# Two graph layers on one core: strip matmuls of edge attributes and gathered rows, one tile at a time

## The chip, the cores and the metric

The kernel runs on one core of a Trainium2 chip. The metric is the device time of one execution in microseconds; the kernel before takes 1001.64 us, the median of three runs (1001.34 to 1003.04).

## The reference

A graph of 6250 nodes with 128 features and 206,250 edges that are sorted by destination goes through two layers. The first is a graph convolution: normalise each row, apply a linear layer and a batch norm, scale by the inverse root of the degree, sum over the edges into the destinations. The second sums 128 edge attributes of each edge into its destination and runs a small MLP on the node rows, the sums and one global row.

```python
h = relu(layernorm(x))
H = batchnorm(h @ W.T + b) * gamma + beta
dinv = rsqrt(1 + segment_sum(ones, dst, N))
out = segment_sum(H[src] * (dinv[src] * dinv[dst])[:, None], dst, N) + H * (dinv * dinv)[:, None]
x = x + relu(out)
h = relu(layernorm(x))
agg = segment_sum(edge_attr, dst, N)
z = relu(concatenate([h, agg, u[zeros]], 1) @ W1 + b1)
x = x + relu(z @ W2 + b2) @ W3 + b3
```

## The kernel before

There are four stages: a setup (loads, degrees, the linear layer), the table of scaled rows H * dinv (kept in SBUF as `table_sb`, 49 blocks of 128 rows in two parts, and written to DRAM), the edge loop, and the MLP. The edge loop is what the change is about.

**The edge loop.** The edges are cut into three thirds (r = 0, 1, 2), and the loop takes S = 27 steps. In step s each third gives one chunk: 4 groups of 5 tiles of 128 edges, so 20 tiles. The tile loop is written out in full, and each engine has its own program, held together by semaphores. A step does the following:

- *Counted tiles* (thirds 0 and 2, d = 2s and 2s + 1, 20 tiles each). VectorE makes the one-hot operands `lo_hot` and `key_hot` for four tiles at a time, a quad (`make_quad`, L871 and L876). TensorE multiplies them into counts (`build`, L975). ScalarE saves the counts of two tiles, a pair (`save_pair`, L821). When all ten pairs of d are saved, TensorE multiplies the counts by the 49 blocks of the table (`multiply`, L990): these 49 matmuls are placed behind the builds 4 to 19 of the next d, three (once four) behind each build. `FIRST_PART = 4` keeps builds 0 to 3 bare.
- *Row tiles* (third 1). GpSimd gathers 128 rows of the table for each tile by an indirect DMA (L809), 20 in a step. TensorE sums them with a one-hot `rows_hot` (`sum_rows`, L1024).
- *Attribute tiles* (all three thirds). SyncE loads the attributes of one group, 320 KB, at a time into a ring (L800). TensorE sums them with a one-hot `attr_hot` or `rows_hot` (`sum_chunk`, L1010). VectorE makes the one-hots (`make_hot`, L885).
- *Placing*. The sums of a chunk lie in `ps_sums`. ScalarE saves them (`save_sums`, L840), TensorE places them (`place_sums` L1038, `place_product` L1047) and VectorE adds the result to the accumulator `acc` (`add`, L926).

**A set of strips.** A one-hot of a chunk is only 32 slots wide, so the matmuls of `sum_rows` and `sum_chunk` use 32 of the 128 columns of the array: group g writes partitions 32g to 32g + 31. Four matmuls, one for each group, of the same tile t are called a *set* here. They are f32, and the profile records each twice: a set is x8 in a row, and a whole chunk (5 sets) is x40.

**The order on TensorE** is fixed by the loop at the end of its program: ten quads b = 0 to 9 in a step, each with four builds and their multiplies, and behind the quad what is due. `SUM_AT, ROWS_AT = (2, 5, 8), (1, 3, 4, 6, 8)` puts the three chunks of attributes, five sets in a row, behind quads 2, 5 and 8, and one set of rows behind quads 1, 3, 4, 6 and 8. On VectorE `make_rows_hot` and `make_attr_hot` of the step stand behind quad 0, ahead of quad 1:

```python
if b == 0:
    make_rows_hot(s)
    make_attr_hot(3 * s)
    if s >= 1:
        join(2 * s - 2)
```

The rings: `ATTRS = 6` groups of attributes, five tiles of four gathered blocks (`gathered`, one place for each t), two quads of one-hots, two pairs of counts in PSUM. The weights of the MLP (`w1_sb`, `w2_sb`, `w3_sb`) are loaded in the setup.

Of the kernel before, what the change touches and what calls it, by code (L numbers as in the profile page):

```python
# [11 lines left out]
ALU = mybir.AluOpType  # L12
# [19 lines left out]
def gnn_kernel(nc, x, src, dst, edge_attr, w_gcn, b_gcn, gamma, beta, u, w1, b1, w2, b2, w3, b3, out):  # L32
# [19 lines left out]
    def width(c):  # L52
        return min(BC, NB - c * BC)
# [7 lines left out]
    with ExitStack() as ctx:  # L61
# [20 lines left out]
        mean = sb("mean", [P, NB])  # L82
        var = sb("var", [P, NB])
        rstd = sb("rstd", [P, NB])
        shift = sb("shift", [P, NB])
# [19 lines left out]
        w1_sb = sb("w1_sb", [P, 3, P])  # L105
        w2_sb = sb("w2_sb", [P, P])
        w3_sb = sb("w3_sb", [P, P])
# [5 lines left out]
        def layer_norm_stats(v, link, stats, var_ready, root_ready, norm_ready):  # L113
# [86 lines left out]
        with ExitStack() as scope:  # L200
# [9 lines left out]
            stats = sb("stats", [P, NB, 6], scope=scope)  # L210
            bstats = sb("bstats", [P, CHUNKS, 6], scope=scope)
# [29 lines left out]
             w_turned, wg_ready, b1u_done, stats_done, h_ready, h_turned, ht_ready, lin_ready, lin_saved,  # L241
# [3 lines left out]
                "w_turned wg_ready b1u_done stats_done h_ready h_turned ht_ready lin_ready lin_saved "  # L245
                "bn_ok".split())
            W_LOADS = 10
# [5 lines left out]
            with nc.Block() as block:  # L253
                @block.sync
                def _(sp):
# [19 lines left out]
                    sp.dma_start(w1_sb[:], w1.rearrange("(k p) n -> p k n", p=P)).then_inc(w_in, 16)  # L275
                    sp.dma_start(w2_sb[:], w2).then_inc(w_in, 16)
                    sp.dma_start(w3_sb[:], w3).then_inc(w_in, 16)
# [33 lines left out]
                def _(v):  # L311
# [76 lines left out]
                    layer_norm_stats(v, link, stats, var_ok, root_ok, norm_ok)  # L388
# [41 lines left out]
                    v.wait_ge(b1u_done, 1)  # L430
                    v.tensor_tensor(b1u[:], ps_small[:, 448:449], B1, ALU.add)
# [42 lines left out]
                def _(pe):  # L474
# [48 lines left out]
                    pe.matmul(ps_small[:, 448:449], w1_sb[:, 2, :], U, start=True, stop=True).then_inc(b1u_done, 1)  # L523
# [66 lines left out]
        with ExitStack() as scope:  # L590
# [7 lines left out]
            with nc.Block() as block:  # L598
# [80 lines left out]
        ATTRS = 6  # L679
# [4 lines left out]
                for q in range(FIRST_PART, CT)}  # L684
        PLACES = ("rows", "dense0", "attr0", "attr2", "dense1")
        SUM_AT, ROWS_AT = (2, 5, 8), (1, 3, 4, 6, 8)
# [18 lines left out]
        with ExitStack() as scope:  # L705
# [12 lines left out]
            gathered = sb("gathered", [P, GT, CG, P], scope=scope)  # L718
# [9 lines left out]
            gather_in = [sem(f"gather_in{t}", scope) for t in range(GT)]  # L728
# [14 lines left out]
            with nc.Fori(0, passes):  # L743
# [18 lines left out]
                with nc.Fori(0, chunk_passes):  # L762
                    with nc.Block() as block:
# [11 lines left out]
                        def _(pool):  # L775
                            pool.dma_reset()
                            for s in (attr_hots, rows_hots, sums_saved, place_hots, placed, added, *gather_in):
                                pool.sem_clear(s)
# [551 lines left out]
```

## Time and profile before

| what | value |
| --- | --- |
| median of three runs | 1001.64 us |
| the profiled execution: its own time / its span | 1003.8 us / 1002.1 us |
| edge loop, first build to last placement | about 164 to 918 us |
| busy in the span: TensorE matmul / weight load | 831.4 us (83%) / 663.1 us (66%) |
| busy in the span: VectorE / ScalarE / GpSimd | 59% / 53% / 62% |
| granted TensorE clock, mean | 0.934 |

The stages have different limits, so the shares of the whole span say little: what decides is what a step of the loop waits for, as there are 27 of them. Matmuls are pipelined: the distance from the start of one to the start of the next is the price, not the duration of one.

### The profile page before, as it was taken

How to read it: one execution, taken by the hardware profiler on the slowest of the kernel's cores; microseconds unless marked ns; L12 is line 12 of the kernel's file. 1: busy time of each engine (PE TensorE's matmuls, PEld its weight loads, DVE VectorE, ACT ScalarE, POOL GpSimd, SP SyncE). 2: the span in 40 equal slices, each digit the busy share in tenths (PEclk: the TensorE clock that was granted, in tenths of full speed). 3: DMA queues.
4: the chain of work that ended last, by engine and by line, in shares of the span. 5: the costliest groups of instructions: out<-in, count | busy, mean ns of one | idle time of the engine just before them, and what ended most of it. 6: DMA issues, size and time to landing. Idle time of an engine off the chain costs nothing. (4 is left out here: it accounts for less than half of the span.)

```text
span 1002.1 us, 23602 instructions
## 1 busy us (share of the span) xinstructions
PE 831.4 (83%) x9338; PEld 663.1 (66%) x9338; DVE 586.3 (59%) x1266; ACT 528.2 (53%) x922; POOL 622.8 (62%) x592
## 2 busy tenths in 40 slices
PE   1795152799999999999999999999999999998587
PEld 0664131587777777777777777777777787776255
DVE  5985865454655555556555655455555555553944
ACT  0383061455555555555555555555555555553685
POOL 2000116777777777777777777777777777752514
PEclk9997555899999999999999999999999999999889
DMA  7000043555655655666556665565666656652203
GB/s 185 25 2 1 2 129 101 194 192 182 208 171 192 206 189 182 198 206 208 186 179 204 207 189 181 185 197 182 203 208 207 204 179 187 206 173 72 60 22 107
DMA packets 87594, 158.08 MB, mean 158 GB/s; under 512 B 15415, under 2 KB 35189, under 8 KB 87485
## 3 DMA queue, kind: packets, MB, share of 16 engines
q1 hardware_dynamic: 70204, 121.12, 36.5%
q0 software_dynamic: 17280, 35.42, 12.8%
q8 instruction: 78, 1.28, 0.5%
q14 instruction: 32, 0.25, 0.1%
HBM read 150.08 MB, written 6.41 MB: 156 GB/s over the span
## 5 line engine op out<-in xcount | busy, mean ns | idle before, releaser
L809 POOL DMA_INDIRECT gathered<-scaled_h_table,index x540 | 566.8, 1050 | 171.8 <-issue 162.5
L821 ACT CAST counts_sb<-ps_counts 128x588 fp32r<-128x588 f32 x540 | 386.5, 730 | 318.4 <-PE ps_counts L975 318.4
L990 PE MATMUL ps_product<-table_sb,counts_sb 128*120 128x256 f32 x2646 | 466.2, 315 | 0.3 <-ACT counts_sb L821 0.3
L990 PEld LDWEIGHTS ps_product<-table_sb,counts_sb 128*120 128x120 f32 x2646 | 391.3, 188 | 2.2 <-ACT counts_sb L821 0.6
L975 PE MATMUL ps_counts<-key_hot,lo_hot 128*128 128x294 bf16 x1080 | 307.5, 307 | 67.2 <-DVE key_hot L876 64.9
L876 DVE TENSOR_TENSOR key_hot<-key,iota_key 128x1176 bf16<-128x1176 f16 x270 | 206.7, 765 | 0.0
L926 DVE TENSOR_TENSOR acc<-acc,ps_product 128x96 f32 (+1 forms) x135 | 37.1, 275 | 286.8 <-PE ps_product L1038 165.2
L975 PEld LDWEIGHTS ps_counts<-key_hot,lo_hot 128*128 128x128 bf16 x1080 | 104.4, 101 | 144.7 <-ACT counts_sb L821 71.7
L871 DVE TENSOR_TENSOR lo_hot<-src_lo,iota_lo 128x512 bf16<-128x512 f16 x270 | 113.6, 421 | 36.8 <-PE ps_counts L975 35.8
L1010 PE MATMUL ps_sums<-attr,attr_hot 128*32 128x128 f32 x2160 | 72.0, 280 | 0.5 <-DMA attr<-in_edge_attr_dram 0.3
L1010 PEld LDWEIGHTS ps_sums<-attr,attr_hot 128*32 128x32 f32 x2160 | 57.2, 112 | 12.2 <-issue 8.2
L1024 PE MATMUL ps_sums<-gathered,rows_hot 128*32 128x128 f32 x1080 | 57.5, 285 | 8.5 <-DMA gathered<-scaled_h_table,index 8.5
L601 POOL MEMSET acc<- 128x6346 f32 x1 | 5.4, 5386 | 88.7 <-issue 88.7
L885 DVE TENSOR_TENSOR attr_hot<-rel,iota_w 128x640 f32<-128x640 int16 x54 | 44.4, 822 | 14.3 <-PE ps_sums L1010 14.3
L840 ACT COPY sums_sb<-ps_sums 128x128 f32<-128x128 f32 (+1 forms) x81 | 25.5, 315 | 31.3 <-PE ps_sums L1010 31.0
L1150 POOL TENSOR_TENSOR x_ring<-xs,b_rows 128x512 f32<-128x512 f32 (+1 forms) x13 | 15.7, 1208 | 38.7 <-DVE y_ring L1204 33.8
L1024 PEld LDWEIGHTS ps_sums<-gathered,rows_hot 128*32 128x32 f32 x1080 | 23.6, 109 | 23.2 <-DMA gathered<-scaled_h_table,index 9.4
L1038 PE MATMUL ps_product<-place_hot,sums_sb 128*128 128x96 f32 x216 | 38.5, 281 | 0.0
L1010 PE MATMUL ps_sums<-attr,rows_hot 128*32 128x128 f32 x1080 | 35.1, 275 | 0.0
L1038 PEld LDWEIGHTS ps_product<-place_hot,sums_sb 128*128 128x128 f32 x216 | 31.4, 194 | 5.5 <-issue 5.5
L1010 PEld LDWEIGHTS ps_sums<-attr,rows_hot 128*32 128x32 f32 x1080 | 27.8, 110 | 3.7
L156 DVE TENSOR_TENSOR deg_hot<-rel,iota_deg 128x5760 bf16<-128x5760 int16 x9 | 28.2, 3148 | 3.3 <-PE ps_low L188 3.2
(193 smaller groups left out, 690.0 us busy)
## 6 DMA issues: line engine op xcount, KB each, us to landing
attr<-in_edge_attr_dram SPq DMA_DIRECT2D x324, 320.0 KB, 4.6
gathered<-scaled_h_table,index POOLq DMA_INDIRECT x540
scaled_h_table<-row_ring SPq DMA_DIRECT2D x12, 256.0 KB, 2.3
xs<-in_x_dram SPq DMA_DIRECT2D x12, 256.0 KB, 5.4
out_dram<-y_ring SPq DMA_DIRECT2D x12, 256.0 KB, 2.3
raw_d<-in_dst_dram SPq DMA_DIRECT2D x1, 540.0 KB
raw_s<-in_src_dram SPq DMA_DIRECT2D x1, 540.0 KB
raw_d<-in_dst_dram SPq DMA_DIRECT2D x1, 265.0 KB
```

The lines of the kernel that those rows point to most:

```text
L156: v.tensor_tensor(hot[b % 2][:], offsets.unsqueeze(2).to_broadcast(whole), iota_deg[:].unsqueeze(1).to_broadcast(whole), ALU.is_equal).the ...
L809: pool.indirect_dma_start(gathered[:, t, g, :], None, table, bass.IndirectOffsetOnAxis(ap=index[:, s * CG + g, t:t + 1], axis=0),).then_in ...
L821: act.copy(counts_sb[d % 2][:, :, 2 * k * WT:(2 * k + 2) * WT] .rearrange("p h (t n) -> p t h n", n=WT), ps_counts[n % 2][:, :, 0:KEYS].re ...
L871: v.tensor_tensor(lo_hot[:, n % 2], src_lo[:, tiles].rearrange("p (b c) -> p b c", c=2).unsqueeze(2) .to_broadcast(whole), iota_lo[:].unsq ...
L876: v.tensor_tensor(key_hot[:, n % 2], key[:, tiles].rearrange("p (b c) -> p b c", c=2).unsqueeze(2) .to_broadcast(whole), iota_key[:].unsqu ...
L885: return v.tensor_tensor(target[:], offsets.unsqueeze(2).to_broadcast(whole), iota_w[:].unsqueeze(1).to_broadcast(whole), ALU.is_equal)
L926: v.tensor_tensor(win, win, new, ALU.add).then_inc(added, 1)
L975: pe.matmul(ps_counts[n // 2 % 2][:, c, 0:KEYS], lo_hot[:, b, half, :, c], key_hot[:, b, half, :, c], start=True, stop=True).then_inc(buil ...
L990: ins = pe.matmul(ps_product[d % 2][0:CP, 0:2 * P], counts_sb[d % 2][:, h, :], table_sb[:, h, :, :].rearrange("p a f -> p (a f)"), start=( ...
L1010: ins = pe.matmul(ps_sums[g * W:(g + 1) * W, 1, 0:P], hot[:, g * GT + t, :], attr[:, (a * CG + g) % ATTRS, t * P:(t + 1) * P], start=(t == ...
L1024: ins = pe.matmul(ps_sums[g * W:(g + 1) * W, 0, 0:P], rows_hot[:, g * GT + t, :], gathered[:, t, g, :], start=(t == 0), stop=(t == GT - 1))
L1038: ins = pe.matmul(ps_product[place_bank(n)][:, first:first + WC], sums_sb[:, k, :], place_hot[:, n % 2, :], start=True, stop=True)
```

## The change

The chunk of attributes is no longer summed five sets in a row. A step is run in 20 pairs of counted tiles, and behind each pair TensorE does one set, by a list of 20 (`SUMS`): five of attributes, two of rows, five of attributes, two of rows, five of attributes, one of rows. With it:

- the ring of attributes grows from 6 to 8 groups, the ring of gathered tiles shrinks from 5 to 4 (16 blocks);
- the sums of rows have their own save and semaphore (`save_rows`, `rows_saved`), and the third chunk of attributes is saved at the end of its own step;
- on VectorE `make_rows_hot` and `join` move behind quad 1, `make_attr_hot` of the first chunk moves to quad 7 of the step before, and two more operations move by one quad;
- the placings keep their sequence, at pairs 3, 4, 7, 14 and 15;
- the weights of the MLP are loaded at the start of the MLP, with the one-column matmul for `b1u` there too, and the small layer-norm buffers live in their stages.

```diff
-        ATTRS = 6
+        ATTRS = 8
+        GATHERS = 4
...
+        SUMS = ([(0, t) for t in range(GT)] + [(3, 0), (3, 1)] + [(1, t) for t in range(GT)] + [(3, 2), (3, 3)] +
+                [(2, t) for t in range(GT)] + [(3, 4)])
-        SUM_AT, ROWS_AT = (2, 5, 8), (1, 3, 4, 6, 8)
...
@@ GpSimd, the gathers
-                                    if s >= 1:
-                                        pool.wait_ge(rows_used, (s - 1) * GT + t + 1)
+                                    n = s * GT + t
+                                    if n >= GATHERS:
+                                        pool.wait_ge(rows_used, n - GATHERS + 1)
...
@@ ScalarE
+                            def save_rows(s):
+                                act.wait_ge(rows_used, GT * (s + 1))
+                                if s >= 1:
+                                    act.wait_ge(placed, place_no("rows", s - 1) + 1)
+                                act.copy(sums_sb[:, 0, :], ps_sums[:, 0, 0:P]).then_inc(rows_saved, 1)
...
+                                for p in range(2 * PAIRS):
+                                    save_pair(2 * s + p // PAIRS, p % PAIRS)
+                                    if p == 0 and s >= 1:
+                                        save_rows(s - 1)
+                                    if p == 5:
                                         save_sums(3 * s)
...
+                                    if p == 19:
+                                        save_sums(3 * s + 2)
                                         save_low(2 * s)
...
@@ VectorE
+                            make_attr_hot(0)
                             for s in range(S):
                                 for b in range(2 * QUADS):
                                     make_quad(2 * QUADS * s + b)
-                                    if b == 0:
+                                    if b == 1:
                                         make_rows_hot(s)
-                                        make_attr_hot(3 * s)
                                         if s >= 1:
                                             join(2 * s - 2)
...
+                                    if b == 7 and s < S - 1:
+                                        make_attr_hot(3 * s + 3)
...
@@ TensorE
+                            def sum_attr(a, t):
                                 r, s = BLOCK_OF[a % 3], a // 3
...
+                                if t == 0:
...
+                                    if a >= 1:
+                                        pe.wait_ge(sums_saved, a)
+                                    for g in range(CG):
+                                        n = a * CG + g
+                                        pe.wait_ge(attr_in[n % ATTRS], 16 * (n // ATTRS + 1))
                                 hot = rows_hot if r == 1 else attr_hot
...
                                 for g in range(CG):
+                                    ins = pe.matmul(ps_sums[g * W:(g + 1) * W, 1, 0:P], hot[:, g * GT + t, :],
+                                                    attr[:, (a * CG + g) % ATTRS, t * P:(t + 1) * P],
+                                                    start=(t == 0), stop=(t == GT - 1))
+                                if t == GT - 1:
+                                    ins.then_inc(summed, 1)
...
-                                for b in range(2 * QUADS):
-                                    d = 2 * s + b // QUADS
-                                    for q in range(b % QUADS * QUAD, (b % QUADS + 1) * QUAD):
+                                for p in range(2 * PAIRS):
+                                    d = 2 * s + p // PAIRS
+                                    for q in (p % PAIRS * 2, p % PAIRS * 2 + 1):
                                         build(d, q)
                                         if d >= 1 and q in PART:
                                             multiply(d - 1, PART[q])
-                                    if b == 1 and s >= 1:
+                                    what, t = SUMS[p]
+                                    if what < 3:
+                                        sum_attr(3 * s + what, t)
+                                    else:
+                                        sum_rows(s, t)
+                                    if p == 3 and s >= 1:
                                         place_sums(3 * s - 1)
...
@@ MLP, SyncE and TensorE
+                    sp.dma_start(w1_sb[:], w1.rearrange("(k p) n -> p k n", p=P)).then_inc(w_in, 16)
+                    sp.dma_start(w2_sb[:], w2).then_inc(w_in, 16)
+                    sp.dma_start(w3_sb[:], w3).then_inc(w_in, 16)
...
+                        if c == 0:
+                            pe.wait_ge(w_in, 48)
+                            pe.matmul(ps_3[0][:, 0:1], w1_sb[:, 2, :], U, start=True, stop=True).then_inc(b1u_done, 1)
```

TensorE at the start of a step (end of the step before, builds 0 to 3, first builds of quad 1), before:

```order
L975 MATMUL ps_counts<-key_hot,lo_hot 128x294
L990 MATMUL ps_product<-table_sb,counts_sb 120x256 x4
L975 MATMUL ps_counts<-key_hot,lo_hot 128x294 x5
L990 MATMUL ps_product<-table_sb,counts_sb 120x256 x3
L975 MATMUL ps_counts<-key_hot,lo_hot 128x294
L990 MATMUL ps_product<-table_sb,counts_sb 120x256 x3
```

The same place in the changed kernel (build is L974 there, multiply L989, a set of attributes L1009, of rows L1023):

```order
L974 MATMUL ps_counts<-key_hot,lo_hot 128x294
L989 MATMUL ps_product<-table_sb,counts_sb 120x256 x4
L1023 MATMUL ps_sums<-gathered,rows_hot 32x128 x4
L974 MATMUL ps_counts<-key_hot,lo_hot 128x294 x2
L1009 MATMUL ps_sums<-attr,attr_hot 32x128 x4
L974 MATMUL ps_counts<-key_hot,lo_hot 128x294 x2
L1009 MATMUL ps_sums<-attr,attr_hot 32x128 x4
L974 MATMUL ps_counts<-key_hot,lo_hot 128x294
L989 MATMUL ps_product<-table_sb,counts_sb 120x256 x3
```

Three sets now stand where the bare builds were alone, and every later pair ends with one set too.

VectorE at the start of a step (quad 9 of the step before, quads 0 and 1 are pairs of `lo_hot` and `key_hot`), before:

```order
L871 TENSOR_TENSOR lo_hot<-src_lo,iota_lo 128x512
L876 TENSOR_TENSOR key_hot<-key,iota_key 128x1176
L885 TENSOR_TENSOR rows_hot<-rel,iota_w 128x640
L885 TENSOR_TENSOR attr_hot<-rel,iota_w 128x640
L910 TENSOR_TENSOR product<-ps_product,product_low 120x128
L903 TENSOR_SCALAR place_hot<-iota_c,dense_now 120x96
L871 TENSOR_TENSOR lo_hot<-src_lo,iota_lo 128x512
L876 TENSOR_TENSOR key_hot<-key,iota_key 128x1176
```

The same place in the changed kernel:

```order
L868 TENSOR_TENSOR lo_hot<-src_lo,iota_lo 128x512
L873 TENSOR_TENSOR key_hot<-key,iota_key 128x1176
L868 TENSOR_TENSOR lo_hot<-src_lo,iota_lo 128x512
L873 TENSOR_TENSOR key_hot<-key,iota_key 128x1176
L882 TENSOR_TENSOR rows_hot<-rel,iota_w 128x640
L907 TENSOR_TENSOR product<-ps_product,product_low 120x128
L900 TENSOR_SCALAR place_hot<-iota_c,dense_now 120x96
```

Quad 1 no longer stands behind the two one-hots, the join and a place one-hot.

## Rows read from the trace of the kernel before

**Rows 1.** Timeline of TensorE, three step starts: start us, us, what [idle before].

```profile
526.63 0.94 PE L975 MATMUL ps_counts<-key_hot,lo_hot 128*128 128x294 bf16 x4
529.31 0.29 PE L975 MATMUL ps_counts<-key_hot,lo_hot 128*128 128x294 bf16 x1 [1.74 <-DVE key_hot L876]
...
556.36 0.29 PE L975 MATMUL ps_counts<-key_hot,lo_hot 128*128 128x294 bf16 x1 [1.74 <-DVE key_hot L876]
```

**Rows 2.** Waits of the whole run: us in total, times, longest.

```profile
PE ps_counts L975 <- DVE key_hot L876: 64.9, 29, 18.4
```

**Rows 3.** Timeline of VectorE and ScalarE at the same step start.

```profile
526.22 0.82 DVE L885 TENSOR_TENSOR rows_hot<-rel,iota_w 128x640 f32<-128x640 int16 x1
526.36 0.73 ACT L821 CAST counts_sb<-ps_counts 128x588 fp32r<-128x588 f32 x1 [0.26 <-PE ps_counts L975]
...
526.95 0.82 DVE L885 TENSOR_TENSOR attr_hot<-rel,iota_w 128x640 f32<-128x640 int16 x1
```

**Rows 4.** Timeline of TensorE, one set alone between two builds, and its weight loads.

```profile
517.09 0.31 PE L975 MATMUL ps_counts<-key_hot,lo_hot 128*128 128x294 bf16 x1
...
517.59 0.30 PE L975 MATMUL ps_counts<-key_hot,lo_hot 128*128 128x294 bf16 x1
...
518.17 0.43 PE L1024 MATMUL ps_sums<-gathered,rows_hot 128*32 128x128 f32 x8
518.52 0.10 PEld L975 LDWEIGHTS ps_counts<-key_hot,lo_hot 128*128 128x128 bf16 x1 [0.20 <-issue]
518.53 0.30 PE L975 MATMUL ps_counts<-key_hot,lo_hot 128*128 128x294 bf16 x1
```

**Rows 5.** Timeline of TensorE, the three runs of sets of a step.

```profile
506.69 0.30 PE L975 MATMUL ps_counts<-key_hot,lo_hot 128*128 128x294 bf16 x1
...
508.51 0.31 PE L975 MATMUL ps_counts<-key_hot,lo_hot 128*128 128x294 bf16 x1
...
514.10 0.69 PE L975 MATMUL ps_counts<-key_hot,lo_hot 128*128 128x294 bf16 x4
...
516.02 0.29 PE L975 MATMUL ps_counts<-key_hot,lo_hot 128*128 128x294 bf16 x1
...
522.21 0.31 PE L975 MATMUL ps_counts<-key_hot,lo_hot 128*128 128x294 bf16 x1
...
524.24 0.46 PE L1047 MATMUL ps_product<-place_hot,product 120*128 120x96 f32 x2
524.54 0.30 PE L975 MATMUL ps_counts<-key_hot,lo_hot 128*128 128x294 bf16 x1
```

**Rows 6.** Stretches around clock dips: from:to, busy of PE, PEld, DVE, ACT, POOL, PEclk, DMA, GB/s.

```profile
443.75:446.46 2.71, 0.90 (x7) 0.29 (x5) 2.71 (x7) 2.10 (x5) 2.25 (x2) 1.00 1.01 377
446.46:449.87 3.41, 3.41 (x16) 3.06 (x17) 0.84 (x2) 0.95 (x2) 2.55 (x3) 0.50 0.24 69
828.75:832.17 3.42, 3.41 (x16) 3.08 (x17) 0.88 (x2) 0.92 (x2) 2.51 (x3) 0.50 0.42 146
```

**Rows 7.** Timeline of TensorE, the step start behind the first of those dips.

```profile
472.28 0.94 PE L975 MATMUL ps_counts<-key_hot,lo_hot 128*128 128x294 bf16 x4
```

**Rows 8.** The gathers: duration ns min/median/max, first and last start us.

```profile
L809 POOL DMA_INDIRECT gathered<-scaled_h_table,index x540: 940/947/2114, 163.9 to 893.9; - x180
```

**Rows 9.** Timeline of TensorE, the last set of rows and the first placing at the end.

```profile
905.99 0.40 PE L1024 MATMUL ps_sums<-gathered,rows_hot 128*32 128x128 f32 x8
...
915.07 0.58 PE L1038 MATMUL ps_product<-place_hot,sums_sb 128*128 128x96 f32 x4
```

**Rows 10.** Start of the MLP in the timeline.

```profile
919.09 9.22 SPq L1115 DMA_DIRECT2D xs<-in_x_dram  x12
...
919.76 1.02 PE L1264 MATMUL ps_two<-acc,w_sb 128*128 128x512 f32 x2
...
922.86 1.28 ACT L1217 ACTIVATE relu_ring<-conv_ring,dinv 128x128 f32<-128x128 f32 x4
```

**Rows 11.** Loads of W2 and W3 in the setup: count, KB each, us to landing.

```profile
w_sb<-in_L_gnn_W_dram SPq DMA_DIRECT2D x2, 64.0 KB, 5.0
```

More of the change, by code:

```diff
@@ L727, in gnn_kernel @@
             attr_in = [sem(f"attr_in{k}", scope) for k in range(ATTRS)]
-            gather_in = [sem(f"gather_in{t}", scope) for t in range(GT)]
+            gather_in = [sem(f"gather_in{k}", scope) for k in range(GATHERS)]
+            rows_saved = sem("rows_saved", scope)
             with nc.Block() as block:
@@ L776, in _ @@
                             pool.dma_reset()
-                            for s in (attr_hots, rows_hots, sums_saved, place_hots, placed, added, *gather_in):
+                            for s in (attr_hots, rows_hots, sums_saved, rows_saved, place_hots, placed, added, *gather_in):
                                 pool.sem_clear(s)
@@ L834, in save_sums @@
                                 act.wait_ge(summed, a + 1)
-                                if a % 3 == 2:
-                                    act.wait_ge(rows_used, GT * (a // 3 + 1))
                                 if a >= 1:
                                     act.wait_ge(placed, attr_place(a - 1) + 1)
-                                first = 0 if a % 3 == 2 else 1
-                                act.copy(sums_sb[:, first:, :], ps_sums[:, first:, 0:P]).then_inc(sums_saved, 1)
-                            for s in range(S):
-                                for b in range(2 * QUADS):
-                                    d = 2 * s + b // QUADS
-                                    for k in range(2):
-                                        save_pair(d, b % QUADS * 2 + k)
-                                    if b == 0 and s >= 1:
-                                        save_sums(3 * s - 1)
-                                    if b == 2:
+                                act.copy(sums_sb[:, 1, :], ps_sums[:, 1, 0:P]).then_inc(sums_saved, 1)
@@ L1002, in sum_chunk @@
                                 hot = rows_hot if r == 1 else attr_hot
-                                if a >= 1:
-                                    pe.wait_ge(sums_saved, a)
                                 for g in range(CG):
-                                    n = a * CG + g
-                                    pe.wait_ge(attr_in[n % ATTRS], 16 * (n // ATTRS + 1))
-                                for t in range(GT):
-                                    for g in range(CG):
-                                        ins = pe.matmul(ps_sums[g * W:(g + 1) * W, 1, 0:P],
-                                                        hot[:, g * GT + t, :],
-                                                        attr[:, (a * CG + g) % ATTRS, t * P:(t + 1) * P],
-                                                        start=(t == 0), stop=(t == GT - 1))
@@ L1018, in sum_rows @@
-                                pe.wait_ge(gather_in[t], 16 * CG * (s + 1))
-                                if t == 0 and s >= 1:
-                                    pe.wait_ge(sums_saved, 3 * s)
+                                n = s * GT + t
                                 if t == 0:
                                     pe.wait_ge(rows_hots, s + 1)
+                                    if s >= 1:
+                                        pe.wait_ge(rows_saved, s)
+                                pe.wait_ge(gather_in[n % GATHERS], 16 * CG * (n // GATHERS + 1))
```

85 lines of the change are left out of this document (36 added, 49 removed).

## The prediction

> **What bounds the kernel now.** I read the page's shares first, then the waits, then the timeline of one step of the loop, engine by engine, and the granted clock last. The edge loop is most of the time, and its steps are alike: one starts its second quad at 529.31 and the next at 556.36, so a step is 27.05 us [rows 1]. TensorE works through the step without a break but for one place: the four bare builds at its start begin at 526.63 and the fifth at 529.31, 2.68 us later, 1.74 us of it idle for `key_hot` [rows 1]. This returns: 64.9 us in 29 waits, the longest the 18.4 us before the first build [rows 2]. What is late is VectorE, which makes `rows_hot` and `attr_hot`, 0.82 us each, ahead of quad 1 [rows 3]. So the loop is bound by what TensorE issues plus this one wait; other engines set its length nowhere else.
>
> One resource is nearly as long. The 540 gathers start from 163.9 to 893.9, 730 us, or 1.35 us each with the gap between two [rows 8]: 20 of them make 27.0 us, as long as a step. They run ahead, though: the last begins at 893.9 and its rows are used at 905.99 [rows 8, 9].
>
> **What the change removes.** Quad 1 now stands ahead of the one-hots. Its buffers come free with the last build of the step before; VectorE begins its next operation about 526.2, `rows_hot`, and ScalarE reads the pair of that last build at 526.36 [rows 3], so the quad can start then. It needs some 1.1 us (the first of the two parts 0.3 to 0.4, `key_hot` 0.8, estimated from the distance between such operations) and be ready near 527.5. TensorE now has four builds and three sets to do before it asks for it, which brings it past 528. The wait goes. Four builds 0.13 us apart (the 0.69 of a clean row of four less the 0.30 of the last, by three [rows 5]) take 0.53 of the 2.68, so the removal is worth **2.15 us a step**.
>
> **What the change adds.** The same 20 sets are issued, but each now stands alone. What a set alone costs is in the trace: two builds with three multiplies between them are 0.50 apart (517.09, 517.59), and with a set behind the multiplies 0.94 (517.59, 518.53) [rows 4]. A set alone is 0.44. Five in a row cost 508.51 − 506.69 − 0.50 = 1.32, and six in a row (five of attributes, one of rows, then a placing of 524.54 − 524.24 = 0.30) 2.33 − 0.50 − 0.30 = 1.53 [rows 5]. All three fit 0.22 for the run plus 0.22 for each set in it. The fixed part shows in the trace as 0.20 of idle before the next weight load [rows 4].
>
> The Trainium skill has a rule that speaks against this change: in "TensorEngine Tiling (Array Packing)", Key Properties, it says that changing the tiling mode drains the engine, while tiles of one mode run side by side; by that rule every run of sets pays a drain, whatever its length, and the sum below stands as it is. By the other reading, that an isolated set pays only its 0.22, the sum is that of the first rival.
>
> Before, a step had three runs (5, 5 and 6 sets) and four sets alone: 7 fixed parts. Now it has 20. That is 13 × 0.22 = **2.9 us a step** more. Four of the 20 stand directly behind bare builds, where a run was dearer: four builds and five sets took 516.02 − 514.10 = 1.92 [rows 5], which less 4 × 0.13 is 1.40, or 0.08 over 1.32. That is **0.3 us a step** more. The placings stay five; those that come behind a set instead of behind multiplies may cost 0 to 0.3 more, which I leave to the range.
>
> So a step becomes 27.05 − 2.15 + 2.9 + 0.3 = **28.1 us**, and 26 steps 26 × 1.05 = **+27.3 us**. The bounds: 27.8 (no surcharge behind builds) gives +19.5, 28.4 (dearer placings) +35.
>
> **The clock.** Five times in the loop the granted clock falls to 0.50 of full for 3.4 us, so from 2.4 to 1.2 GHz, the third at 446.46 and the last at 828.75. Ahead of the third TensorE was busy 0.90 of 2.71 us: the dip follows the wait at the start of a step [rows 6]; I found the other four behind the same place. Such a step takes 472.28 − 443.75 = 28.53 us, 1.5 more than 27.05 [rows 6, 7]. Without the wait I expect none of them: **−7.5 us**. If they stay, 0.
>
> **What is moved elsewhere.** The first `attr_hot` (0.82 [rows 3]) now stands ahead of the first build: **+0.8** at the start of the loop; step 0 as a whole waits for gathers, so −2 to +4 there. In the MLP the first matmul on W1 stood at 919.76, 0.7 after SyncE's first load at 919.09 [rows 10]. Now it waits for three loads that are issued only there. Such loads took 5.0 us to land in the setup [rows 11]; the third, issued about 1 us after the first, is there by 925 at the latest. The matmul then starts near 923 to 925. It also holds the next transposes, and through them VectorE and the second `relu_ring` of ScalarE, at 922.86 [rows 10], so the delay reaches ScalarE's chain with some 2 to 4 us: **+3**. The one-column matmul and its add lie under these waits, and the loads removed from the setup are behind no wait that TensorE or ScalarE has: 0 for both, and at most a few tenths if that cover is gone.
>
> The rest hides. The ring of 8 groups lets a whole chunk load while the two before it are summed, nine pairs ahead. With four gathered tiles GpSimd may start a tile when the one four places before it is summed; by the list that is at least 14 pairs of 1.44 us, 20 us, ahead of its own set, and the four gathers of a tile take 5.4. ScalarE has one copy more in a step (0.3 us) and each pair of 1.44 us (0.50 + 0.94 [rows 4]) leaves it 0.7 beside the save of 0.73 [rows 3].
>
> **Sum.** 27.3 − 7.5 + 0.8 + 3 = +23.6 us. The profiled execution took 1003.8, so 1027.4; it stands 2.2 above the median of the three runs shown. Against that median I forecast **1025 us**. Its own range, from 19.5 − 7.5 − 2 + 2 = +12 to 35 + 0 + 4 + 4 = +43, is 1014 to 1045. A measurement can tell about 0.2%, 2 us, from no change.
>
> **Rivals.** *The sets cost no more alone than in a row* (faster). The Trainium skill gives a reason: by "TensorE: Matmul & The Clock Gate", Step-by-step, the engine pulls a weight load ahead of running matmuls where it goes to the background buffer. What speaks against it is the idle 0.20 before the weight load behind a set [rows 4], in a place built just as all the new ones are. If it held, a step of TensorE would be 27.05 − 2.15 = 24.9, below the 27.0 of its gathers, and the gathers would set the loop: the last one starts at 893.9 and takes about 1; it lands before 905.99, where its set ran without a wait, and I take 3 us for that. So the set comes near 898 [rows 8, 9]. Of the 9.1 us from there to the first placing at 915.07 [rows 9] the last quad, some 2.4, now lies ahead of it. The loop ends 8 + 2.4 = 10.4 earlier. With +3 in the MLP: −7, **994 us**. Chance 0.07. Half of the surcharge hidden gives 26.5 and the same bound of the gathers, with less to spare: within 0.2% of now only by accident, 0.03.
>
> *ScalarE is late at the step's start* (slower still). The first set of a step waits for `sums_saved` of the chunk that ended with the step before, and ScalarE saves that only behind the last pair: from the start of the last build 0.3 until it is done, 0.73 for the pair's save and about 0.3 for the copy, some 1.35 in all [rows 3, 4]. TensorE spends four multiplies (0.6), a set (0.44) and two builds (0.26) until it asks, 1.3 in all. The two are equal within 0.1, and that is the point from which it decides: if ScalarE has one copy ahead of it, each step waits 0.3 to 0.7, 26 × 0.7 = +18, **1043 us**. Chance 0.10, of which a third lies above 1045.
>
> *The gathers hold TensorE up* because only four tiles are kept. By the sequence the fourth set of rows of a step is tight only in step 1, so a few us at most; inside the range.
>
> **How the numbers follow.** The forecast has 0.80, the faster rival 0.07, no change 0.03, the slower rival 0.10. Faster 0.07, same 0.03, slower 0.90. The range takes the forecast's own, 1014 to 1045, with most of the slower rival in it; what is left out is some 0.13 with the faster cases.
>
> **What would show it.** Right: steps of 27.8 to 28.4 with no wait for `key_hot` at their start, two builds 0.94 apart around each set of attributes, 0.2 of idle before the weight load behind it, no half clock in the loop after the first steps, first matmul on W1 3 to 5 us into the MLP. Wrong: two builds around a set 0.7 apart and waits of TensorE for gathered rows (the first rival), or a wait for `sums_sb` at the first set of each step (the second). A step below 27 would refute the sum.

## The result and the profile after

The changed kernel takes **1024.36 us** (median of 8 runs, 1023.59 to 1025.78), beside 1003.18 us (1001.34 to 1004.86) for the kernel before on the same chip: a ratio of 1.0216, 95% interval 1.0204 to 1.0228. It is slower by 21 us. The profiled execution has a span of 1023.7 us against 1002.1, so 21.6 more.

Timeline of TensorE at the start of a step of the changed kernel (start us, us, operation). The first row is the first build of this step, the last one that of the next:

```profile
507.08 0.43 PE L974 MATMUL ps_counts<-key_hot,lo_hot 128*128 128x294 bf16 x2
507.44 0.42 PE L1009 MATMUL ps_sums<-attr,attr_hot 128*32 128x128 f32 x8
507.80 0.43 PE L974 MATMUL ps_counts<-key_hot,lo_hot 128*128 128x294 bf16 x2
508.17 0.43 PE L1009 MATMUL ps_sums<-attr,attr_hot 128*32 128x128 f32 x8
508.52 0.31 PE L974 MATMUL ps_counts<-key_hot,lo_hot 128*128 128x294 bf16 x1
508.56 0.61 PE L989 MATMUL ps_product<-table_sb,counts_sb 128*120 128x256 f32 x3
509.02 0.31 PE L974 MATMUL ps_counts<-key_hot,lo_hot 128*128 128x294 bf16 x1
509.06 0.62 PE L989 MATMUL ps_product<-table_sb,counts_sb 128*120 128x256 f32 x3
509.61 0.43 PE L1009 MATMUL ps_sums<-attr,attr_hot 128*32 128x128 f32 x8
509.97 0.30 PE L974 MATMUL ps_counts<-key_hot,lo_hot 128*128 128x294 bf16 x1
...
534.99 0.43 PE L974 MATMUL ps_counts<-key_hot,lo_hot 128*128 128x294 bf16 x2
```

A step is 534.99 − 507.08 = 27.91 us, and so is every one of the 25 steps behind step 0; before it was 27.05 [rows 1]. No row of this stretch has an idle time: the place that waited 1.74 us for `key_hot` has none. A set behind multiplies puts two builds 509.97 − 509.02 = 0.95 apart, as one set alone did before [rows 4].

The weight loads of TensorE around two of these sets (the bracket is the idle time before, and what ended it):

```profile
507.80 0.11 PEld L974 LDWEIGHTS ps_counts<-key_hot,lo_hot 128*128 128x128 bf16 x2 [0.20 <-issue]
...
509.97 0.10 PEld L974 LDWEIGHTS ps_counts<-key_hot,lo_hot 128*128 128x128 bf16 x1 [0.20 <-issue]
```

Behind every set the next weight load starts 0.20 us late; "issue" means that the profile names nothing it waited for. The waits of the whole run (us, times, longest) say the same: 298 of these waits stand under issue and 109 of the same length under ScalarE, 407 for the 405 sets that a build follows.

```profile
PEld ps_counts L974 <- issue: 59.9, 298, 0.4
POOL gathered L804 <- PE ps_sums L1023: 49.6, 44, 2.0
...
PEld ps_counts L974 <- ACT counts_sb L816: 21.8, 109, 0.4
...
PE ps_counts L974 <- DVE key_hot L873: 19.2, 1, 19.2
```

The wait for `key_hot` is left at the first build alone, where before 29 made 64.9 us [rows 2]. GpSimd now waits for TensorE to free a gathered tile (49.6 us): behind step 0 the gathers are ahead, not late.

Stretches of the loop and of the start of the MLP (from:to, busy of PE, PEld, DVE, ACT, POOL, granted clock, DMA share, GB/s):

```profile
187.40:194.20 6.80, 6.17 (x43) 4.33 (x44) 1.42 (x4) 1.45 (x2) 5.15 (x6) 0.50 0.22 54
194.20:934.90 740.70, 738.92 (x8186) 528.36 (x8182) 409.73 (x917) 400.07 (x684) 523.30 (x518) 1.00 0.58 184
934.90:945.10 10.20, 5.69 (x14) 3.29 (x15) 1.96 (x4) 2.25 (x7) 4.22 (x5) 0.50 0.74 210
```

Behind step 0 the clock stays at 2.4 GHz to the end of the loop; the five dips [rows 6] are gone. Step 0 itself waits, as the timeline of TensorE there shows, once for attributes and three times for gathers:

```profile
169.95 0.65 PE L1009 MATMUL ps_sums<-attr,attr_hot 128*32 128x128 f32 x8 [4.47 <-DMA attr<-in_edge_attr_dram]
176.07 0.42 PE L1023 MATMUL ps_sums<-gathered,rows_hot 128*32 128x128 f32 x8 [0.25 <-DMA gathered<-scaled_h_table,index]
182.86 0.43 PE L1023 MATMUL ps_sums<-gathered,rows_hot 128*32 128x128 f32 x8 [1.37 <-DMA gathered<-scaled_h_table,index]
188.03 0.65 PE L1023 MATMUL ps_sums<-gathered,rows_hot 128*32 128x128 f32 x8 [3.66 <-DMA gathered<-scaled_h_table,index]
```

The start of the MLP, all engines:

```profile
934.79 0.26 DVE L923 TENSOR_TENSOR acc<-acc,ps_product 128x96 f32 x1 [0.68 <-PE ps_product L1048]
935.69 0.38 SPq L1120 DMA_DIRECT2D w_sb<-in_L_gnn_W_dram  x1
...
940.52 0.59 PE L1274 MATMUL ps_three<-cols,w_sb 128*128 128x1 f32 x2 [3.54 <-DMA w_sb<-in_L_gnn_W_dram]
940.97 2.05 PE L1278 MATMUL ps_two<-acc,w_sb 128*128 128x512 f32 x2
...
944.71 1.28 ACT L1228 ACTIVATE relu_ring<-conv_ring,dinv 128x128 f32<-128x128 f32 x4 [1.06 <-DVE conv_ring L1184]
```

TensorE waits 3.54 us for the weights; the first matmul on W1 starts 5.3 us behind the first load, before 0.7 [rows 10], and takes 2.05 instead of 1.02 at half clock. ScalarE's second `relu_ring` comes 9.0 us behind the first load instead of 3.8.

Where the 21.6 us went, from the starts of the steps and the last addition of each trace: up to the first build +0.5, step 0 +1.9, steps 1 to 25 +13.7 (25 × 0.86 = 21.5, less 7.7 of the dips), last step and tail +0.4, MLP +5.0 (83.6 to 88.7).

### The profile page after: what moved, and what is told of

The parts are those of the page before. It is cut to its first block and busy times, and to the rows that moved or that the text cites. A ratio compares the mean times of both kernels' runs of the same rounds, so it can differ in the third digit from the quotient of the medians.

```text
span 1023.7 us, 23657 instructions
## 1 busy us (share of the span) xinstructions
PE 897.9 (88%) x9338; PEld 633.7 (62%) x9338; DVE 596.2 (58%) x1266; ACT 526.9 (51%) x949; POOL 603.2 (59%) x592
## 5 line engine op out<-in xcount | busy, mean ns | idle before, releaser
L804 POOL DMA_INDIRECT gathered<-scaled_h_table,index x540 | 547.2, 1013 | 208.0 <-issue 150.9
L816 ACT CAST counts_sb<-ps_counts 128x588 fp32r<-128x588 f32 x540 | 393.4, 729 | 367.6 <-PE ps_counts L974 364.7
L989 PE MATMUL ps_product<-table_sb,counts_sb 128*120 128x256 f32 x2646 | 487.9, 314 | 0.0
L989 PEld LDWEIGHTS ps_product<-table_sb,counts_sb 128*120 128x120 f32 x2646 | 388.7, 186 | 0.3 <-ACT counts_sb L816 0.3
L974 PE MATMUL ps_counts<-key_hot,lo_hot 128*128 128x294 bf16 x1080 | 309.8, 304 | 19.2 <-DVE key_hot L873 19.2
L974 PEld LDWEIGHTS ps_counts<-key_hot,lo_hot 128*128 128x128 bf16 x1080 | 99.8, 101 | 122.1 <-issue 59.9
L1009 PE MATMUL ps_sums<-attr,attr_hot 128*32 128x128 f32 x2160 | 115.7, 286 | 4.5 <-DMA attr<-in_edge_attr_dram 4.5
L1009 PEld LDWEIGHTS ps_sums<-attr,attr_hot 128*32 128x32 f32 x2160 | 42.7, 108 | 56.1 <-issue 34.2
L1023 PE MATMUL ps_sums<-gathered,rows_hot 128*32 128x128 f32 x1080 | 57.7, 286 | 5.3 <-DMA gathered<-scaled_h_table,index 5.3
L1009 PE MATMUL ps_sums<-attr,rows_hot 128*32 128x128 f32 x1080 | 58.0, 287 | 0.0
L1039 PE MATMUL ps_product<-place_hot,sums_sb 128*128 128x96 f32 x216 | 43.6, 304 | 0.0
L1023 PEld LDWEIGHTS ps_sums<-gathered,rows_hot 128*32 128x32 f32 x1080 | 21.3, 108 | 24.7 <-DMA gathered<-scaled_h_table,index 6.0
L907 DVE TENSOR_TENSOR product<-ps_product,product_low 120x128 f32<-120x128 f32 x54 | 15.6, 288 | 31.4 <-ACT product_low L825 31.4
L1009 PEld LDWEIGHTS ps_sums<-attr,rows_hot 128*32 128x32 f32 x1080 | 21.3, 108 | 19.3 <-issue 0.5
```

The costliest lines, as they stand in the source:

```text
L804: pool.indirect_dma_start(gathered[:, n % GATHERS, g, :], None, table, bass.IndirectOffsetOnAxis(ap=index[:, s * CG + g, t:t + 1], axis=0) ...
L816: act.copy(counts_sb[d % 2][:, :, 2 * k * WT:(2 * k + 2) * WT] .rearrange("p h (t n) -> p t h n", n=WT), ps_counts[n % 2][:, :, 0:KEYS].re ...
L974: pe.matmul(ps_counts[n // 2 % 2][:, c, 0:KEYS], lo_hot[:, b, half, :, c], key_hot[:, b, half, :, c], start=True, stop=True).then_inc(buil ...
L989: ins = pe.matmul(ps_product[d % 2][0:CP, 0:2 * P], counts_sb[d % 2][:, h, :], table_sb[:, h, :, :].rearrange("p a f -> p (a f)"), start=( ...
L1009: ins = pe.matmul(ps_sums[g * W:(g + 1) * W, 1, 0:P], hot[:, g * GT + t, :], attr[:, (a * CG + g) % ATTRS, t * P:(t + 1) * P], start=(t == ...
L1023: ins = pe.matmul(ps_sums[g * W:(g + 1) * W, 0, 0:P], rows_hot[:, g * GT + t, :], gathered[:, n % GATHERS, g, :], start=(t == 0), stop=(t ...
```

## The experiments

All are told by their step of TensorE (distance of the first builds of two steps) as well as by their time. e3, e4, e6, e7 and e10 were executed once each. The first asks whether the stall alone explains the kernel before.

**e1: the kernel before, with the one-hots and the join behind quad 1, nothing else.**

```diff
-                                    if b == 0:
+                                    if b == 1:
                                         make_rows_hot(s)
                                         make_attr_hot(3 * s)
```

> The kernel before with one edit: the two one-hots and the join of a step start stand behind quad 1 instead of ahead of it, on VectorE alone. Theory (the wait of 1.74 us for key_hot comes from those operations; the dips of the clock follow it): the wait and the half clock in the loop are gone; TensorE alone would need 24.9 us a step, so the gathers set the pace, 26.3 to 27.0 us a step; 980 to 997 us. Rival (ScalarE's saves at the step start would hold the fifth build anyway): the wait changes its name, steps stay at 26.7 to 27.05, the dips stay; 996 to 1003 us.

Measured 1015.01 us (median of 4 runs, 1009.31 to 1017.54), ratio 1.0109 (1.0066 to 1.0151). Both theories missed: it is slower. The waits of this kernel:

```profile
PE ps_sums L1024 <- DMA gathered<-scaled_h_table,index: 50.1, 28, 5.5
...
PE ps_counts L975 <- DVE key_hot L876: 18.4, 1, 18.4
```

The stall is gone, and the few steps that wait for nothing are 25.63 us long; but 24 of the 27 steps wait for gathered rows, 15 of them by more than 1.5 us. Behind seven of these waits the clock falls to half. Stretches around the first of these dips:

```profile
238.00:241.80 3.80, 1.54 (x20) 0.86 (x22) 0.40 (x3) 0.87 (x3) 2.89 (x4) 1.00 0.56 207
241.80:245.20 3.40, 3.40 (x46) 2.91 (x46) 2.44 (x7) 1.33 (x3) 2.74 (x3) 0.50 0.30 72
```

The last gather ends at 909.9 us, before at 895.0: the gathers themselves went slower. So the theory was right that the stall would go and that the gathers would set the pace; wrong were the pace (27.56 us a step on the mean of steps 1 to 25, not 26.3 to 27.0) and the half clock, which did not go.

**e2: the changed kernel, with each chunk of attributes in a run of five again.**

```diff
+        SUMS = {4: 0, 11: 1, 18: 2, 5: (3, 0), 6: (3, 1), 12: (3, 2), 13: (3, 3), 19: (3, 4)}
...
+                                    if p in (4, 11, 18):
+                                        for t in range(GT):
+                                            sum_attr(3 * s + SUMS[p], t)
+                                    elif p in SUMS:
+                                        sum_rows(s, SUMS[p][1])
```

> The changed kernel with one edit: the attribute sets are summed five in a row again, behind pairs 4, 11 and 18; the sets of rows, the rings, the saves and VectorE's order stay as changed. Theory (each run of sets has a fixed price of 0.22 us): TensorE needs 12 fixed parts less, 27.9 - 2.6 = 25.3 us a step, with up to 0.8 of waits at the step start, and the gathers set the pace at 26.3 to 27.0; 982 to 1001 us. Rival (the loss lies in the rings, the second save or the new sequence, and not in the sets standing alone): steps stay near 27.9; 1015 to 1025 us.

Measured 999.11 us, ratio 0.9964 (0.9949 to 0.9979), within the expected range and 25 us below the changed kernel. Undisturbed steps are 25.70 us. TensorE waits 29.6 us in 13 waits for gathered rows, the gathers go at 27.0 a step and end at 895.0: they bind.

**e3: the changed kernel, with the one-hots of rows and the join ahead of quad 1 again.**

```diff
-                                    if b == 1:
+                                    if b == 0:
                                         make_rows_hot(s)
```

> The changed kernel with one part undone: rows_hot and the join stand ahead of quad 1 again. Theory (the wait was taken away by VectorE's order): VectorE starts rows_hot only after the last set of rows, so quad 1 is some 0.7 to 1.0 us late, each step is 28.6 to 28.9 us and the wait for key_hot is back at every step start; 1042 to 1050 us. Rival (the sets that now stand between the bare builds cover it, whatever VectorE's order): steps of 27.9, 1024 us.

Measured 1055.19 us, above the expected 1042 to 1050; the steps behind step 0 are 29.07 to 29.12. Its waits:

```profile
DVE rows_hot L882 <- PE ps_sums L1023: 70.5, 26, 2.7
PE ps_counts L974 <- DVE key_hot L873: 46.7, 27, 19.2
```

The stall is back, so it was VectorE's order that had taken it away. It is 1.06 us a step (27.5 us in 26), a little above the expected 0.7 to 1.0, for the reason expected: in the changed order the last set of rows ends the step, so `rows_hot` waits 2.7 us for its buffer, with quad 1 queued behind it. The step is 1.17 us longer in all; where the other 0.1 goes is open.

**e4: the changed kernel, each set of attributes replaced by one matmul of 128 columns** (it sums one group of each set instead of four).

```diff
-                                for g in range(CG):
-                                    ins = pe.matmul(ps_sums[g * W:(g + 1) * W, 1, 0:P], hot[:, g * GT + t, :],
+                                ins = pe.matmul(ps_sums[:, 1, 0:P],
+                                                hot[:, t * CG:(t + 1) * CG, :].rearrange("p a n -> p (a n)"),
```

> The changed kernel with each attribute set of four matmuls of 32 columns replaced by one f32 matmul of 128 columns at the same place; so three quarters of the attributes are left out and the sums are others. Theory (the fixed price is that of going from the whole array to strips and back): two builds around it are 0.70 to 0.76 us apart instead of 0.95, the idle of 0.20 us before the next weight load is gone; TensorE needs about 24.6 us a step and the gathers take over at 26.3 to 27.0; 982 to 1001 us. Rival (any f32 matmul alone among multiplies drains the engine): 0.95 and 0.20 stay, steps of 27.9, 1024 us.

Measured 1008.45 us; undisturbed steps 24.47. Builds around a wide matmul are 0.71 to 0.72 apart behind multiplies (at the median), as expected, so it costs 0.22 and nothing fixed. The weight loads show why:

```profile
400.30 0.32 PEld L1008 LDWEIGHTS ps_sums<-attr,attr_hot 128*128 128x128 f32 x2
400.54 0.21 PEld L974 LDWEIGHTS ps_counts<-key_hot,lo_hot 128*128 128x128 bf16 x2
```

No idle time stands behind the wide matmul, where a set of strips leaves 0.20. The time missed what was expected for the second time in the same way: waits of 57.0 us for gathered rows, with dips behind them.

**e5: the kernel before, with the weights of the MLP loaded at its start.**

```diff
@@ setup, SyncE
-                    sp.dma_start(w1_sb[:], w1.rearrange("(k p) n -> p k n", p=P)).then_inc(w_in, 16)
...
@@ MLP, SyncE
+                    sp.dma_start(w1_sb[:], w1.rearrange("(k p) n -> p k n", p=P)).then_inc(w_in, 16)
```

> The kernel before, with one part of the change alone: the three weights of the MLP and b1u are loaded and worked out at the start of the MLP. Theory: TensorE's first matmul of the MLP has to wait for loads that are issued at its start (in the profile after the change 5.3 us from the first issue to the first W1 matmul, against 0.7 us in [rows 10]), and TensorE stands at half clock by then; the MLP takes 84 + 4 to 5 us, the edge loop stays as it was: 1006.5 to 1008.5 us, ratio 1.004 to 1.006. Rival: most of the wait is hidden by the loads of x that the MLP's first additions need anyway, +0 to +1.5 us. Second rival, that the 5 us come from how the loop ends: no difference here (under 1 us).

Measured 1007.89 us, ratio 1.0047 (1.0033 to 1.0062): +5.0, the loop unchanged (it ends at 917.3). Its MLP's start in the timeline, and as a stretch with the granted clock:

```profile
917.90 0.38 SPq L1109 DMA_DIRECT2D w_sb<-in_L_gnn_W_dram  x1
...
922.46 0.58 PE L1263 MATMUL ps_three<-cols,w_sb 128*128 128x1 f32 x2 [3.26 <-DMA w_sb<-in_L_gnn_W_dram]
```

```profile
917.00:927.20 10.20, 5.85 (x14) 3.29 (x15) 2.23 (x4) 2.42 (x7) 4.40 (x5) 0.50 0.80 211
```

The picture of the changed kernel again, without any of its loop. The two rivals are out.

**e6: e2 with one of four gathers a tile.**

```diff
-                                    for g in range(CG):
+                                    for g in range(1):
                                         pool.indirect_dma_start(
```

> Sets of attributes in runs of five in the changed kernel, as in the second experiment, with one of four gathers of each row tile alone (three quarters of the gathered rows are left out, every set reads the same gathered block). Theory, that GpSimd's gathers bound that experiment and that TensorE's own step is 25.7 us: no wait of TensorE for gathered rows, no half clock inside the loop, every step 25.7; 164.8 + step 0 of 34 + 25 steps of 25.7 + last step and tail of 35 + MLP of 88.7 = 965 us, range 962 to 972. Rival, that the uneven steps of the second experiment come from TensorE or ScalarE: steps of 27 on the mean stay and the time stays at 996 to 1002 us.

Measured 955.89 us. All steps behind step 0 are 25.68 to 25.76, without a wait for gathers and without half clock in the loop: the gathers were the bound of e2. The time is 6 us below the expected range because step 0 took 23.8 us and not 34: the gathers had bound it too. What holds TensorE now, in its timeline at a step's start and around a run of five:

```profile
497.20 0.70 PE L972 MATMUL ps_counts<-key_hot,lo_hot 128*128 128x294 bf16 x4
498.46 0.30 PE L972 MATMUL ps_counts<-key_hot,lo_hot 128*128 128x294 bf16 x1 [0.56 <-ACT counts_sb L814]
...
501.38 0.30 PE L972 MATMUL ps_counts<-key_hot,lo_hot 128*128 128x294 bf16 x1
501.43 0.62 PE L987 MATMUL ps_product<-table_sb,counts_sb 128*120 128x256 f32 x3
501.97 1.30 PE L1007 MATMUL ps_sums<-attr,attr_hot 128*32 128x128 f32 x40
503.20 0.46 PE L1046 MATMUL ps_product<-place_hot,product 120*128 120x96 f32 x2
503.50 0.30 PE L972 MATMUL ps_counts<-key_hot,lo_hot 128*128 128x294 bf16 x1
```

Four bare builds run ahead of ScalarE, and the fifth waits 0.56 us for it to save the counts.

**e7: the same with few gathers, the attribute sets two, two and one behind three pairs.**

```diff
-        SUMS = {4: 0, 11: 1, 18: 2, 5: (3, 0), 6: (3, 1), 12: (3, 2), 13: (3, 3), 19: (3, 4)}
+        SUMS = {1: (0, 0, 2), 3: (0, 2, 4), 4: (0, 4, 5), 8: (1, 0, 2), 10: (1, 2, 4), 11: (1, 4, 5),
+                15: (2, 0, 2), 17: (2, 2, 4), 18: (2, 4, 5), 5: (3, 0), 6: (3, 1), 12: (3, 2), 13: (3, 3), 19: (3, 4)}
```

> As the kernel with few gathers beside it, with the sets of attributes two, two and one behind three pairs instead of five behind one: 9 runs of attribute sets a step and 5 of rows, 14 against 8 there and 20 in the changed kernel. Theory, that each run of strips has a fixed part for itself: the step lies on the line between 25.70 with 8 runs and 27.91 with 20, 0.184 each, so 26.8 us (26.6 to 27.0) and 26 x 1.1 = 29 us more than the kernel beside it. Rival, that the price hangs on something else that spreading brings (the saves of ScalarE, the order on VectorE, the wait for the first set): a step near 25.7 or near 27.9.

Measured 977.16 us, steps of 26.39 to 26.42: between the two, but 0.4 below the line that I had drawn. The medians of the distances from one build to the next tell what the line left out; they are worked out from the starts of builds in 19 steps of each trace:

| distance, us | e6 | e7 | changed |
| --- | --- | --- | --- |
| two bare builds | 0.13 | 0.13 | 0.14 |
| behind a set of 1 / 2 / 5, less the 0.50 of multiplies or the 0.13 of a bare build | 0.45 / – / 1.31 | 0.45 / 0.66 / – | 0.45 / – / – |
| last bare build to the fifth, at a step's start | 0.85 | 0.85 (two sets) | 0.58 (one set) |
| second to third bare build of the second half | 0.37 | 0.80 (two sets) | 0.58 (one set) |
| a set, with a placing behind it that stood without one in e6 | – | +0.11 | +0.11 |
| whole step | 25.70 | 26.40 | 27.91 |

A run of n sets costs 0.22 + 0.22 n in all of them. But e6 has two waits for ScalarE, 0.72 and 0.24 us a step (0.85 and 0.37 less 0.13), that sets behind bare builds cover. So 12 runs more than e6 give 12 × 0.22 + 4 × 0.11 − 0.96 = +2.1 (measured 2.21), and 6 runs more 6 × 0.22 + 2 × 0.11 − 0.9 = +0.6 (measured 0.70). The line failed because its lower end held waits.

**e8: e2 with the weights of the MLP in the setup again** (the reverse of e5's edit, `ATTRS = 7`).

> The second experiment (attribute sets in runs of five, the rest of the change kept) with the weights of the MLP loaded in the setup again and 7 groups of attributes in the ring. Theory: the loop stays bound by the gathers (27.0 a step), the MLP gives back 4 to 5 us: 994 to 996 us against 999 of the second experiment, ratio to the kernel before 0.991 to 0.993. Rival: a ring of 7 groups makes TensorE wait for attributes, or the load is hidden, and it stays at 998 to 1000 us.

Measured 996.32 us, ratio 0.9926 (0.9909 to 0.9942): 0.3 above the expected range, faster than both kernels. The gathers end at 895.7, as before. From the last addition to the end its trace takes 84.7 us against e2's 87.8: the MLP gives back 3.2 us and not the 4 to 5 expected.

**e9: e8 with the sets of rows spaced evenly.**

```diff
-        SUMS = {4: 0, 11: 1, 18: 2, 5: (3, 0), 6: (3, 1), 12: (3, 2), 13: (3, 3), 19: (3, 4)}
+        SUMS = {4: 0, 11: 1, 18: 2, 5: (3, 0), 9: (3, 1), 12: (3, 2), 16: (3, 3), 19: (3, 4)}
```

> The kernel of the eighth experiment (attribute sets in runs of five, weights of the MLP loaded in the setup, rings of 7 groups and 16 gathered blocks) with its five sets of gathered rows behind pairs 5, 9, 12, 16 and 19 instead of 5, 6, 12, 13 and 19, so that they come nearly evenly. Theory: the gathers are never held up by a full ring there, they go at their own 27.0 us a step whatever TensorE does, and their last one ends near 895 us; even spacing only turns TensorE's long waits into short ones: within 2 us of the eighth experiment (994 to 998 us). Rival: the waits come from two sets in a row and the half clock behind them costs the loop time; then it gains 2 to 5 us (991 to 994 us) and the last gather ends earlier by as much.

Measured 996.26 us, ratio 0.9934 (0.9917 to 0.9952), the same as e8. Its waits for gathers are 33.8 us in 29 instead of 29.9 in 14, and the last gather ends at 897.0: shorter waits, no gain. The theory holds.

**e10: e1 with one of four gathers a tile** (the edit of e6).

> The first experiment (the kernel before with the one-hots and the join behind quad 1) with one of four gathers of each row tile alone (three quarters of the gathered rows are left out, every set reads the same gathered block). Theory: the first experiment was slower than before only by the gathers: without them as the bound every step is 25.6 us, TensorE never waits for gathered rows, no half clock in the loop; 164 + 24 + 25 x 25.6 + 35 + MLP of 83.6 = 947 us plus what stands behind the last placement, 2 us, range 943 to 955. Rival: the move itself costs TensorE or VectorE time where the gathers do not matter: steps of 27 and more, 985 us and above.

Measured 951.38 us, steps behind step 0 of 25.61 to 25.83 (all but one at most 25.69), no half clock in the loop. It waits for ScalarE in e6's place:

```profile
393.63 0.94 PE L975 MATMUL ps_counts<-key_hot,lo_hot 128*128 128x294 bf16 x4
394.92 0.30 PE L975 MATMUL ps_counts<-key_hot,lo_hot 128*128 128x294 bf16 x1 [0.34 <-ACT counts_sb L821]
```

So the move alone is worth 27.04 − 25.62 = 1.42 us a step to TensorE, and what made e1 slower goes with the gathers: its waits for them and the half clock behind these.

## Why the prediction was right, and where it missed

The sum was +23.6 us on the profiled execution; it came to +21.6. That 1025 lies so near the measured 1024.36 is partly luck. The loop's steps came out some 5 us cheaper than the sum had them, the start and the MLP 3.6 dearer, and the kernel before stood at 1003.18 in this measurement and not at the 1001.64 that the forecast was added to: the difference was 21.2, the forecast's 23.4. Term by term:

- **A set alone costs 0.22 for itself and 0.22 for the run: right, and shown.** Runs of one, two and five fit it, one wide matmul takes the 0.22 and no fixed part (e4), and putting the sets back in runs takes 2.2 us from TensorE's step (e2, e6). That the 0.20 ahead of the next weight load is a drain of the array is argued: no run separates it from another cost of going from one shape to the other. By the Trainium skill's "TensorEngine Tiling (Array Packing)", Key Properties, changing the tiling mode drains the engine; the price per run agrees with that. By the Trainium skill's "TensorE: Matmul & The Clock Gate", Step-by-step, a weight load is pulled ahead of running matmuls where it goes to the background buffer; e4 agrees, where no mode changes, and behind a set of strips the load waited 0.20 us.
- **The stall: its going was right, its price of 2.15 held only together with the sets.** Alone, the removal is worth 1.42 (e10): behind `key_hot` ScalarE's save of the counts is late next, some 0.7 at this place (0.72 in e6). In the changed kernel two sets behind bare builds cover that wait (none over 0.4 is left), so the 2.15 could stay in this sum. The prediction named nothing as late next there.
- **The surcharge of 0.3 a step behind bare builds was wrong.** A set there costs 0.58 − 0.13 = 0.45 as elsewhere; the 0.08 that I read from [rows 5] was not the run's, as five sets cost 1.31 to 1.32 in e6 behind multiplies and behind bare builds alike. Instead placings behind a set cost 0.11 more each, two more of them than before, which I had left to the range: 27.05 − 2.15 + 2.9 + 0.2 = 28.0. The step came to 27.91 instead of 28.1, the 26 steps (dips apart) to about +22 instead of +27.3. This is the largest miss of the sum.
- **The dips: right.** −7.5 foretold, −7.7 found.
- **The start was mis-sized:** +2.4 instead of +0.8, inside its −2 to +4. The first build came 0.5 later, and step 0 took 1.9 more. How much of the 1.9 is the change's is open: e5, with the loop of before, took 35.3 us in step 0, as long as the changed kernel.
- **The MLP was mis-sized:** +5.0 instead of +3, outside its 2 to 4. The waiting chain was the one foretold, to the second `relu_ring`. The first matmul on W1 came 5.3 us in, a little behind the 3 to 5 named. From the last addition to the end, the five kernels with early weights (before, e1, e8, e9, e10) take 83.6 to 84.8 us and the seven with late ones 87.8 to 88.9. Of those with 6.8 us of half clock at the MLP's start, e1, e8 and e10 take 84.6 to 84.8 and e2, e4 and e6 87.8 (e7 88.9), so the loads are worth 3 to 4. What is left goes with the half clock, which the sum did not have there: among the kernels with early weights, 83.6 without it (before), 84.1 with 3.4 us of it (e9), 84.6 to 84.8 with 6.8. That it is the cause was not tried.
- **ScalarE late for the first set of a step, the slower rival: not there.** No wait for `sums_sb` stands among the waits.
- **The faster rival had the right bound in the wrong kernel.** The gathers do set the loop as soon as TensorE's step is below theirs (e1, e2, e4, e8, e9); e2, e8 and e9 came to 996 to 999 us where 994 was worked out. The changed kernel's 27.91 is above their 27.0.

So the change pays 2.2 us a step for spreading and gets 1.35 for the rest (27.05 to e2's 25.70), of which the gathers at 27.0 would have let it keep next to nothing. What it gains without the spreading lies behind the gathers: their last one ends at 895.0 before and in e2, the last addition at 918.5 and 909.2. Of these 9.2 us, 6.4 are that the last set of rows follows its gather sooner (it starts at 899.6 instead of 905.99), and 2.8 that less of the last step is left behind that set. e2 gives back 4.2 of the 9.2 in the MLP, e8 1.0 of its 6.6.

## What to carry to other kernels

In this kernel, matmuls that use another shape of the array than their neighbours had a price per run beside the one per set: keep them in runs, and spread them only where they cover a wait. Before removing a stall, write down the pace of each other engine: here GpSimd stood 0.05 us behind TensorE, and the stall taken away came back as waits for it, with half clock behind them. An experiment that thins out the next resource (a quarter of the gathers) tells in one run what the removal is worth by itself.

## What the runs showed that I had not expected

**Gathers last longer beside VectorE's one-hots.** In the changed kernel the 111 of 540 gathers that overlap no `lo_hot`, `key_hot`, `rows_hot` or `attr_hot` of VectorE last 0.94 us (at most 0.953); of those that do, 165 are above 0.96 and reach 1.55. The lines of the gathers, changed kernel and e1 (min/median/max ns, first and last start):

```profile
L804 POOL DMA_INDIRECT gathered<-scaled_h_table,index x540: 940/945/1550, 163.6 to 910.4; - x180
```

```profile
L809 POOL DMA_INDIRECT gathered<-scaled_h_table,index x540: 940/948/1606, 164.8 to 909.0; - x180
```

The means tell more than the medians: 1050 ns before, 1013 in the changed kernel, 1075 in e1, where two quads, `rows_hot` and `attr_hot` follow each other without a gap. 540 × 25 ns = 14 us is what e1's last gather is late by (15). By the Trainium skill's "SBUF — State Buffer", Who interferes with whom, a VectorE instruction with two SBUF inputs, as these one-hots are, contends with a GpSimd instruction that reads SBUF. In the trace all gathers above 0.96 us stand beside such instructions; whether issuing a gather is such a read, and whether it is this port, was not tried.

**Half clock at the start of the MLP** comes with and without late weights: 10.2 us in the changed kernel and e5, 6.8 us from 911.4 in e8, 3.4 us from 908.3 in e9. Ahead of it TensorE had the short idle times between the last placings. The execution before had the same idle times there (0.65 and 0.88 us ahead of its last two placings) and stayed at full clock, and why is open.
